# Attention heads in two halves of four key tiles, maxima rows brought by DMA, and two key tiles' weights added before their ones matmul

## The edit

Both attentions take their key tiles in two halves of four (`first_half`, `second_half`) and not in four units of two; after each key tile's scores comes one maxima tile, and the values of four key tiles come together at the end of a half. The causal attention takes its key tiles in the order 0, 7, 1, 6, 2, 5, 3, 4. The maxima are turned by one transpose into a PSUM buffer of the maxima tiles, which thereby has nine slots per head in place of eight; ScalarE copies the high part, VectorE subtracts the low part, and two DMAs write them as two rows of the query stack, which replace the 17 rows and VectorE's multiplication. In the cross attention VectorE adds key tiles 6 and 7 (`add_tail`), and one ones matmul takes their sum in place of two. The quarters' query blocks, and in the causal attention the number of stores, change with it. Of the diff:

```diff
+    TILES = (0, 7, 1, 6, 2, 5, 3, 4) if causal else tuple(range(NC))
+    POS = {i: p for p, i in enumerate(TILES)}
+    HALVES = 2
+    T = NC // HALVES
     HEADS = GROUPS * HPG
     RING = 4
     E_BANKS = 2
-    UNITS = NC // 2
+    SLOTS = NC + 1
     CHAIN = NC - 3
-    assert NE % E_BANKS == 0 and HPG == RING
-
-    MAX_AHEAD = ((1, 4, 5), (1, 6, 7), (2, 0, 1), (2, 2, 3))
-    TURN_ACC_UNIT, OUT_UNIT, TURN_UNIT, SPLIT_TILE = 1, 2, 2, 4
-    READY = 6
+    PAIRS = (0, 3, 1, 2)
+    READY = 3
...
+        def slot(n, j):
+
+            return SLOTS * n + POS[j]
+
+        def turn_slot(n):
+
+            return SLOTS * n + NC
+
+        Z_DMAS = 5 if causal else 1
...
+            def max_rows(n):
+
+                sp.wait_ge(row_hi_done, n + 1)
+                sp.dma_start(f32(qst[n % RING][K_MAX:K_MAX + 1, :]), f32(row_hi[n % 2][:, :])).then_inc(row_in[n % 2], 16)
+                sp.wait_ge(mx_read, turn_slot(n) + 1)
+                sp.dma_start(f32(qst[n % RING][K_MAX + 1:K_EXP, :]), f32(row_lo[n % 2][:, :])).then_inc(row_in[n % 2], 16)
...
-                m = NC * n + j
-                if j == 0:
+                m = slot(n, j)
+                if POS[j] == 0:
                     pe.wait_ge(qk_in[n % RING], 7 * 16 * (n // RING + 1))
-                wait(pe, red_done, m - 1)
+                wait(pe, mx_read, m - 1)
                 for h, a, z in query_tile_blocks(j):
...
             def turn_max(n):
 
-                pe.wait_ge(red_done, NC * (n + 1))
-                pe.wait_ge(shift_hi_done, n + 1)
-                wait(pe, z_done, n - 1)
-                rows = acc[n % 2][:, 0:P]
-                pe.matmul(rows, shift[n % 2][:, :], ident[:, :], is_transpose=True, start=True, stop=False)
-                pe.matmul(rows, shift_hi[:, :], minus[:, :], start=False, stop=True).then_inc(shift_turned, 1)
-
-            def exp_tile(n, i):
-
-                if i == 0:
-                    pe.wait_ge(qrow_done, n + 1)
+                m = turn_slot(n)
+                pe.wait_ge(mx_read, m)
+                pe.transpose(mx[m % 2][0:NC, 0:P], shift[n % 2][:, :], ident[:, :]).then_inc(mx_done, 1)
+
+            def exp_tile(n, p):
+
+                i = TILES[p]
+                if p == 0:
+                    pe.wait_ge(row_in[n % 2], 32 * (n // 2 + 1))
                 for x, (h, a, z) in enumerate(key_tile_blocks(i)):
-                    k = e_before[i] + x
+                    k = e_before[p] + x
                     wait(pe, exp_done, NE * n + k - E_BANKS + 1)
                     pe.matmul(et[k % E_BANKS][:, 0:z - a], kst[n % RING][0:K_EXP, i * P:(i + 1) * P],
...
-            def pair_sum(n, p):
-
-                pe.wait_ge(sum_done, UNITS * n + p + 1)
+            def pair_sum(n, x):
+
+                p = PAIRS[x]
+                pe.wait_ge(sum_done, len(PAIRS) * n + x + 1)
                 sums(n, pt[n % 2][2 * p], lambda j: j == 2 * p)
-                last = sums(n, pair[n % 2][p], lambda j: j > 2 * p)
-                return last
-
-            def values(n, k):
-
-                if k == 0:
+                return sums(n, pair[n % 2][p], lambda j: j > 2 * p)
+
+            def values(n, h):
+
+                if h == 0:
                     pe.wait_ge(v_in[n % RING], 16 * (n // RING + 1))
-                pe.wait_ge(exp_done, NE * n + e_before[2 * k + 2])
+                    wait(pe, z_done, n - 1)
+                pe.wait_ge(exp_done, NE * n + e_before[T * (h + 1)])
                 if causal:
-                    pe.wait_ge(cut_done, NC * n + 2 * k + 2)
-                for i in (2 * k, 2 * k + 1):
-                    last = quarters(n, 0, vst[n % RING][:, i * DK:(i + 1) * DK], pt[n % 2][i], from_tile(i), i == 0)
-                if causal:
-                    if k:
-                        last = pair_sum(n, k - 1)
-                    if k == UNITS - 1:
-                        last = pair_sum(n, k)
-                elif k == UNITS - 1:
-                    sums(n, pt[n % 2][NC - 2], from_tile(0))
-                    sums(n, pt[n % 2][NC - 1], from_tile(0))
-                    pe.wait_ge(sum_done, CHAIN * (n + 1))
-                    last = sums(n, chain[n % 2], from_tile(0))
+                    pe.wait_ge(cut_done, NC * n + T * (h + 1))
+                if h:
+                    if causal:
+                        pair_sum(n, 0)
+                        pair_sum(n, 1)
+                    else:
+                        pe.wait_ge(tail_done, n + 1)
+                        sums(n, tail[n % 2], from_tile(0))
+                for p in range(T * h, T * (h + 1)):
+                    i = TILES[p]
+                    last = quarters(n, 0, vst[n % RING][:, i * DK:(i + 1) * DK], pt[n % 2][i], from_tile(i), p == 0)
+                if h:
+                    if causal:
+                        pair_sum(n, 2)
+                        last = pair_sum(n, 3)
+                    else:
+                        pe.wait_ge(sum_done, CHAIN * (n + 1))
+                        last = sums(n, chain[n % 2], from_tile(0))
                 last.then_inc(av_done, 1)
...
-            def unit(n, k):
-                ahead, j0, j1 = MAX_AHEAD[k]
-                exp_tile(n, 2 * k)
-                if n + ahead < HEADS:
-                    max_tile(n + ahead, j0)
-                    max_tile(n + ahead, j1)
-                if k == TURN_ACC_UNIT and n:
-                    turn_acc(n - 1)
-                exp_tile(n, 2 * k + 1)
-                if k == TURN_UNIT and n + 1 < HEADS:
-                    turn_max(n + 1)
-                if k:
-                    values(n, k - 1)
-                elif n:
-                    values(n - 1, UNITS - 1)
+            def first_half(n):
+                for x in range(T):
+                    exp_tile(n, x)
+                    if n + 1 < HEADS:
+                        max_tile(n + 1, TILES[T + x])
+                if n:
+                    values(n - 1, 1)
+
+            def second_half(n):
+                for x in range(T):
+                    exp_tile(n, T + x)
+                    if x == 0 and n + 1 < HEADS:
+                        turn_max(n + 1)
+                    if x == T - 1 and n:
+                        turn_acc(n - 1)
+                    if n + 2 < HEADS:
+                        max_tile(n + 2, TILES[x])
+                values(n, 0)
 
             pe.wait_ge(ready, READY)
-            for j in range(NC):
+            for j in TILES:
                 max_tile(0, j)
             turn_max(0)
-            for j in range(NC // 2):
+            for j in TILES[:T]:
                 max_tile(1, j)
             for n in range(HEADS):
-                for k in range(UNITS):
-                    unit(n, k)
-            values(HEADS - 1, UNITS - 1)
+                first_half(n)
+                second_half(n)
+            values(HEADS - 1, 1)
             turn_acc(HEADS - 1)
 
...
-            def shift_parts(n):
-                act.wait_ge(red_done, NC * (n + 1))
-                wait(act, shift_turned, n)
-                act.activation(shift_hi[:, 1:M_ROWS].rearrange("p (t c) -> p t c", t=2),
-                               shift[n % 2][:, 1 + NC:M_ROWS].unsqueeze(1).broadcast_to([P, 2, NC]), ACT.Copy)                   .then_inc(shift_hi_done, 1)
+            def max_row_hi(n):
+                m = turn_slot(n)
+                act.wait_ge(mx_done, m + 1)
+                wait(act, row_in[n % 2], 32 * (n // 2))
+                act.activation(row_hi[n % 2][:, :], mx[m % 2][0:NC, 0:P], ACT.Copy).then_inc(row_hi_done, 1)
 
             def copy_acc(n):
-                act.wait_ge(av_done, UNITS * (n + 1))
+                act.wait_ge(av_done, HALVES * (n + 1))
                 wait(act, acc_turned, n)
                 act.activation(acc_sb[:, :], acc[n % 2][:, :], ACT.Copy).then_inc(acc_copied, 1)
...
             for n in range(HEADS):
-                for i in range(NC):
-                    exps(n, i)
-                    if i == 1 and n:
+                for p in range(NC):
+                    exps(n, p)
+                    if p == T and n:
                         copy_acc(n - 1)
-                    if i == SPLIT_TILE and n + 1 < HEADS:
-                        shift_parts(n + 1)
+                    if p == T + 1 and n + 1 < HEADS:
+                        max_row_hi(n + 1)
             copy_acc(HEADS - 1)
...
-            def max_rows(n):
-
-                dve.wait_ge(shift_turned, n + 1)
-                dve.tensor_tensor(qst[n % RING][3 * DK:K_EXP, :].rearrange("r (c f) -> r c f", c=NC),
-                                  acc[n % 2][0:M_ROWS, 0:P].unsqueeze(1).broadcast_to([M_ROWS, NC, P]),
-                                  blk[3 * DK:K_EXP, :, :], ALU.mult).then_inc(qrow_done, 1)
+                    dve.tensor_reduce(out, mx[m % 2][:, :], AX.X, ALU.max, negate=True).then_inc(mx_read, 1)
+
+            def max_row_lo(n):
+
+                m = turn_slot(n)
+                dve.wait_ge(row_hi_done, n + 1)
```

(157 more changed lines are left out.)

26 lines of the change are left out of this document (13 added, 13 removed).

## What the kernel has to compute

```python
def _mha(x, kv, Wq, Wk, Wv, mask, causal):       # 4 batches, 16 heads of 32, S = 1024
    Q, K, V = (einsum('bsd,hdk->bhsk', ...) * mask for each)
    energy = einsum('bhsk,bhtk->bhst', Q, K)
    energy = where(cols >= lengths, -inf, energy)
    if causal: energy = where(cols[None, :] > cols[:, None], -inf, energy)
    score = softmax(energy / sqrt(dk))
    return einsum('bhst,bhtk->bhsk', score, V) * mask
z  = _mha(x, x, ..., causal=True);         x1 = layernorm(x + z)
z  = _mha(x1, context, ..., causal=False); x2 = layernorm(x1 + z)
x3 = layernorm(x2 + mlp(x2))
out = x3 + softmax(x3 @ ctx.T) @ ctx
```

## Where the time went without the edit

| | before |
|---|---|
| median of 3 runs | 3262.28 us (3260.21 to 3273.18) |
| the profiled execution: its time, its span | 3260.82 us, 3259.1 us |
| TensorE matmul busy | 2871.9 us, 88% |
| VectorE busy | 1989.7 us, 61% |
| GpSimd busy | 1440.7 us, 44% |
| ScalarE busy | 1384.2 us, 42% |
| mean granted TensorE clock | 0.939 |
| DMA, mean rate over the span | 111 GB/s |

### Profiler output for the unedited kernel

How to read it: one execution, slowest core, us unless ns; L and a number is a source line. 1 busy time by engine, 2 the same in 40 slices (tenths; PEclk the granted TensorE clock), 3 DMA queues, 4 the chain that set the end, 5 groups by cost and what they waited for, 6 DMA issues and landing times. The chain is left out here.

```text
span 3259.1 us, 54153 instructions
## 1 busy us (share of the span) xinstructions
PE 2871.9 (88%) x20864; PEld 2055.0 (63%) x20864; DVE 1989.7 (61%) x3213; ACT 1384.2 (42%) x2817; POOL 1440.7 (44%) x1292
## 2 busy tenths in 40 slices
PE   7997899999999114999799999999999589699999
PEld 6886666666666113788466666666665477587777
DVE  5342666666666445543477777777776688534443
ACT  1221455555555342111166666666666244222222
POOL 0000566666666331000188888888888455200000
PEclk9999899999999556999799999999999799899999
DMA  6554333333332998654322323223231432222210
GB/s 247 182 212 154 89 90 91 105 94 95 93 87 71 181 180 203 219 201 183 103 70 64 89 69 82 72 68 82 64 82 42 140 103 91 91 94 93 91 39 33
DMA packets 239203, 361.80 MB, mean 111 GB/s; under 512 B 28066, under 2 KB 142882, under 8 KB 238948
## 3 DMA queue, kind: packets, MB, share of 16 engines
q1 hardware_dynamic: 238948, 358.34, 37.5%
HBM read 223.49 MB, written 134.76 MB: 110 GB/s over the span
## 5 line engine op out<-in xcount | busy, mean ns | idle before, releaser
L695 DVE TENSOR_REDUCE cross_shift<-cross_mx 128x1 f32<-128x1024 f32 x512 | 603.2, 1220 | 200.0 <-PE cross_mx L505 198.0
L618 ACT ACTIVATE cross_weights<-cross_et 128x512 f32<-128x512 f32 x1024 | 555.7, 595 | 228.1 <-PE cross_et L525 227.4
L664 POOL TENSOR_TENSOR cross_chain<-cross_chain,cross_weights 128x1024 f32<-128x1024 f32 x256 | 612.9, 2394 | 76.5 <-ACT cross_weights L618 48.8
L691 DVE CUSTOM_DVE_ANT_0 self_mx<-self_mx,self_tri 128x128 f32<-128x128 f32 (+7 forms) x512 | 381.6, 776 | 199.1 <-PE self_mx L505 199.1
L618 ACT ACTIVATE self_weights<-self_et 128x512 f32<-128x512 f32 (+3 forms) x768 | 361.9, 490 | 305.6 <-PE self_et L525 293.4
L525 PE MATMUL cross_et<-cross_q_stack,cross_k_stack 113*128 113x512 f32 x1024 | 370.0, 441 | 2.8 <-ACT cross_weights L618 2.8
L656 POOL TENSOR_TENSOR self_pair<-self_weights 128x896 f32<-128x896 f32 (+3 forms) x256 | 327.8, 1281 | 66.5 <-ACT self_weights L618 45.2
L505 PE MATMUL cross_mx<-cross_k_stack,cross_q_stack 97*128 97x512 f32 x1024 | 285.6, 401 | 22.1 <-DMA cross_k_stack<-len_mask 20.4
L525 PE MATMUL self_et<-self_q_stack,self_k_stack 113*128 113x512 f32 (+3 forms) x768 | 277.7, 403 | 3.4 <-ACT self_weights L618 0.7
L539 PE MATMUL cross_acc<-cross_weights,cross_v 128*32 128x256 f32 x4096 | 273.9, 385 | 0.0
L525 PEld LDWEIGHTS cross_et<-cross_q_stack,cross_k_stack 113*128 113x128 f32 x1024 | 168.0, 188 | 165.0 <-ACT cross_weights L618 104.8
(11 more groups left out here) (194 smaller groups left out, 5140.2 us busy)
## 6 DMA issues: line engine op xcount, KB each, us to landing
self_k_stack<-k_split SPq DMA_DIRECT2D x192, 128.0 KB
self_q_stack<-q_split SPq DMA_DIRECT2D x192, 128.0 KB
cross_k_stack<-k_split SPq DMA_DIRECT2D x192, 128.0 KB
cross_q_stack<-q_split SPq DMA_DIRECT2D x192, 128.0 KB
proj_raw<-in_xt SPq DMA_DIRECT2D x16, 1024.0 KB, 8.2
v_heads<-proj_v_batch SPq DMA_DIRECT2D x8, 2048.0 KB, 7.7
q_split<-proj_stage0hi SPq DMA_DIRECT2D x16, 512.0 KB, 3.9
q_split<-proj_stage0lo SPq DMA_DIRECT2D x16, 512.0 KB, 4.8
```

The source lines that it names most:

```text
L618: act.activation(pt[n % 2][i][:, a:z], et[k % E_BANKS][:, 0:z - a], ACT.Exp, scale=SCALE)\
L664: pool.tensor_tensor(chain[n % 2][:, :], so_far[:, :], pt[n % 2][i][:, :], ALU.add).then_inc(sum_done, 1)
L691: dve.tensor_tensor_reduce(out=scores, in0=scores, in1=tri_sb[:, S - end:S], scale=-1.0, scalar=3e38, op0=ALU.add, op1=ALU.min, accum_out= ...
L695: dve.tensor_reduce(out, mx[m % 2][:, :], AX.X, ALU.max, negate=True).then_inc(red_done, 1)
```

## Forecast, written ahead of the run

TensorE was taken to bound both attentions; +2.2 us per cross head (140 us) and +0.9 us per self head (58 us) on 3262 gave 3460, said as 3450 us because some waits should overlap; range 3300 to 3550.

## Measured

New time over old: 1.1426, so slower.

| | before | after |
|---|---|---|
| median | 3263.77 us | 3729.53 us (3726.79 to 3738.04, 4 runs) |
| ratio | | 1.1426, 95% interval 1.1396 to 1.1457 |
| span of the profiled execution | 3259.1 us | 3736.3 us |
| granted TensorE clock over the span | 0.939 | 0.891 |
| self attention, first to last score matmul by key tiles | 339.2 to 1058.9: 719.7 us | 338.9 to 1212.0: 873.1 us |

The account below looks back on a forecast made before the run.

Parts of the forecast that it names:

- the wait for the maxima buffer: Second half of each head, both attentions: TensorE waits for the buffer of the turned maxima, a new wait of 1.9 us.
- an old wait: Self attention: a wait already there before the change shrinks, 0.4 us less per head.
- the pace of four key tiles in a run: Cross attention: without fillers and with two score banks, a tile takes 1.3 us or more; six tiles lose 1.2 us per head.
- the gains: TensorE per cross head: ones group 0.5 us, turn matmul 0.1, fewer full/quarter changes 0.3, sum 0.9; per self head 0.6.
- The clock: TensorE in the cross attention was taken as busy 40.00 of 40 us at full clock; no term for a falling clock.
- The addition on VectorE: Cross attention: one ones matmul group fewer gains 0.5 us per head; VectorE's addition itself got no price.
- Rows of maxima by DMA cost nothing: The maxima rows written by DMA have over 4 us to land and cost nothing.

## Review

### Why the prediction was right in direction and wrong in size

The forecast was slower, 3450 us and at most 3550; it became 3729.53, 466 us more than before where 188 were forecast. The main cause of the measured outcome is that the high part of the turned maxima is copied too late by ScalarE. TensorE waits 1.3 to 1.4 us for the maxima buffer in 63 of 64 self heads and 62 of 64 cross heads, 168 us in all, and its mean clock in both attentions is lower. With that one copy moved ahead of the accumulator copy and the next exponentials, the kernel took 3461.41 us, 268 less. Without that edit, leaving out only VectorE's addition gave 127 us. In the order in which the edits were made one on the other, the 466 us come apart so:

| taken back | kernel | gained |
|---|---|---|
| high part copied earlier | 3461.41 us | 268 us |
| and key tiles 6 and 7 not added on VectorE | 3388.75 us | 73 us |
| and values and pairs of maxima tiles between the key tiles again | 3290.18 us | 99 us |
| rest: DMA rows, one transpose, nine slots, tile order | 3263.77 us (before) | 26 us |

The rest is 32 us and the first row 263 us by the 3258.66 us that the kernel before took beside these three.

The forecast summed to 198 us more: 243 for the wait for the maxima buffer, less 26 of an old wait, 77 for the pace of four key tiles in a run, less 96 of gains. The rows of the table stand against these with 268 for the wait and its clock, 99 for the pace, 73 for an addition that had no price, 26 for the rest, and nothing for the gains. So of the 268 us by which the sum fell short 51 lie in the wait with its clock, 22 in the pace, and 195 in the addition, the rest and gains that did not come.

- **The wait for the maxima buffer** was named, with its chain of ScalarE instructions, and forecast at 1.9 us per head in both attentions. It was 1.38 us in the cross and 1.30 us in the self attention, 168 us in all where 243 were in the sum. TensorE came when it was expected, 2.2 us after the half begins, but the buffer was free after 3.5 us and not 4. The mechanism was right and the wait over-sized.
- **The clock** is the first step that failed. The sum took TensorE's work at the full clock of before, 1.00 in both attentions, and put a falling clock at nothing. After the change the granted clock was 0.87 in the self and 0.93 in the cross attention. The earlier copy took 143 us of waiting away and gained 268, 120 in the self and 148 in the cross attention, both clocks back at 0.99; the other 125 us are put down to the clock. In the self attention that is shown: with nothing freed earlier and the wait filled with six matmuls whose result is overwritten, it went from 873.1 to 811.0 us, at 0.99, and the earlier copy, which takes most of the wait away as well, to 752.8. In the cross attention it is argued only: the same six matmuls left it at 0.94 and gained 5 us. The Trainium skill, "TensorE: Matmul & The Clock Gate", Part 1, says that the gate passes either half or all of the pulses, by how busy the engine has lately been. The 1 us windows agree with the two levels: 0.50 for about 3.4 us of a self head, beginning about 1.7 us after its wait, and 1.00 before and behind that.
- **The addition on VectorE** is the second. The sum had the gain of its ones matmul (0.5 us per cross head) and no price for the addition or for a wait for it, without a reason given. Placed between two maxima, it took 2557 ns and made TensorE wait 94.8 us in 62 of 64 cross heads. With GpSimd's additions cut to 32 columns the same instruction took 1216 ns. Both engines' additions take two inputs from SBUF; VectorE's maxima of before read PSUM and left GpSimd's at 2394 ns, and beside the new addition GpSimd's rose to 2571. The Trainium skill, "SBUF — State Buffer", Terms, says that VectorE and GpSimd arbitrate for one port pair, which the winner holds for its whole instruction while the other is blocked. The trace agrees: in one cross head GpSimd's addition ran from 2200.74 to 2203.18, VectorE's began at 2201.69 and ended at 2204.27, 1.09 us after GpSimd's, and GpSimd's next, begun at 2203.33, took 3.17 us where the mean without the addition on VectorE is 2383 ns. With both tiles through ones matmuls again, and nothing else, the kernel took 3602.18 us, 127 less; after the earlier copy the same edit was worth 73; that fits the clock being back already.
- **The pace of four key tiles in a run on two score banks** was forecast at 1.2 us per cross head from ScalarE's 1.09 us and the handover, and at nothing in the self attention. Score tiles start 1.2 to 1.3 us apart, and bringing the fillers back gained 81 us in the cross attention, 1.3 us per head, but only 19 us in the self attention, 0.3 us per head. The step was right in the cross attention. The weight loads' waits for ScalarE to free a score bank fell with that edit from 224.4 to 33.7 us in the cross and from 109.7 to 31.6 us in the self attention. It changed the place of the values, of the turned accumulator and of the maxima tiles together, so the banks are argued from the starts and these waits and not isolated.
- **The gains** of 0.9 us per cross head (one ones group, one matmul of the turn, fewer changes between full and quarter matmuls) and 0.6 us per self head are the third step that failed: they did not show. The ones group was bought with the addition. With two tiles per group again, the early copy and no addition on VectorE, but with the single transpose still in, the kernel is 0.9% slower than before and not faster, so the gain of 0.1 us for the transpose is not seen. No run shows the 0.3 us for the fewer changes between full and quarter matmuls; the edit that put them back in was 99 us faster, for what else it changed.
- **Rows of maxima by DMA cost nothing**: right as far as shown. TensorE's matmuls never wait for them in any run, and in the changed kernel a weight load did once, for 0.4 us. In the third kernel of the table the self attention still has 32.7 us of waits for VectorE's maxima, and 38.5 us for loads of the key stack where before had 22.8; whether they come from the order of key tiles was not tried.

### What to carry to other kernels

When a buffer is shared by two chains, follow its release through every instruction that stands ahead in the releasing engine's program; a 0.25 us copy placed behind 2 us of other work cost 268 us here, and moving it was a change of two lines. A wait of TensorE should be priced with what the clock does after it: in the self attention 82 us of waits came with 62 us of slower work. Gains whose price no row shows should not be set against costs that rows do show. Before adding SBUF to SBUF work on VectorE, look at what GpSimd does at that time. And look at the number of matmuls started in a window, since a TensorE "busy" for 500 of 500 us had started 4395 in one kernel and 3952 in another.

### What was not expected of the hardware

- VectorE's addition of two 128x1024 tiles in SBUF took 1216 ns alone and 2557 ns while GpSimd was adding, and GpSimd's additions slowed from 2383 to 2571 ns on the mean. Most of that is in the one that follows, 3.17 us in the head looked at.
- The clock does not follow from the length of the waits. With one wait of 1.3 us per self head the clock was 0.87. In the cross attention one wait of 1.4 us per head went with 0.98 when key tiles 6 and 7 went through ones matmuls, and with 0.86 when they were added on VectorE in 1216 ns; the changed kernel, with this wait and the one for the long addition, had 0.93.
- In the cross attention a wait is followed by a stretch at 0.50 in some heads and not in others. Between 2200 and 2320 us that was so in 4 of 6 heads of the changed kernel, in 4 of 6 with the low part's wait filled, in 1 of 7 with the high part copied earlier, in none of 7 with the tail on TensorE, and in all 7 with GpSimd's additions cut short. The second and third of these have the same wait for the tail, 95.0 and 95.4 us in all. What decides between them stays open.
